# Key preparation of a cross-attention kernel: maxima products as pairs of 64-row halves, a ring of two bank pairs, all key copies on ScalarE

**Trace summary.** How to read it: one execution, slowest core, us unless ns; L and a number is a source line. 1 busy time by engine, 2 the same in 40 slices (tenths; PEclk the granted TensorE clock), 3 DMA queues, 4 the chain that set the end, 5 groups by cost and what they waited for, 6 DMA issues and landing times. The chain is left out here.

```text
span 1489.3 us, 32944 instructions
## 1 busy us (share of the span) xinstructions
PE 1423.2 (96%) x13723; PEld 587.0 (39%) x13723; DVE 1214.6 (82%) x1672; ACT 1071.1 (72%) x1884; POOL 103.2 (7%) x230
## 2 busy tenths in 40 slices
PE   7999999899899899999999999999999999999976
PEld 3677878544555232232222222222322222222222
DVE  5666666556588999999999999999999999999025
ACT  1411212232345499999999999999999999999962
POOL 0000000000485100000000000000000000000010
PEclk9999999999999799999999999999999999999987
DMA  7722210210110000000000000000000000000000
GB/s 240 290 113 89 108 70 1 67 43 0 31 37 13 18 2 2 2 2 2 2 2 1 2 2 2 1 2 2 2 2 2 2 2 2 2 1 2 2 1 15
DMA packets 31838, 43.63 MB, mean 29 GB/s; under 512 B 4677, under 2 KB 27914, under 8 KB 30794
## 3 DMA queue, kind: packets, MB, share of 16 engines
q1 hardware_dynamic: 31690, 41.53, 8.1%
HBM read 41.00 MB, written 0.52 MB: 28 GB/s over the span
## 5 line engine op out<-in xcount | busy, mean ns | idle before, releaser
L1762 ACT ACTIVATE probs<-banks 128x512 f32<-128x512 f32 (+1 forms) x1632 | 876.4, 633 | 30.9 <-PE banks L1663 25.4
L1804 DVE TENSOR_REDUCE x_cmax<-banks 128x2 f32<-128x986 f32 x780 | 859.6, 1176 | 12.1 <-PE banks L1678 10.6
L1696 PE MATMUL banks<-probs,v_nat 128*9 128x256 f32 x6464 | 511.8, 384 | 2.9 <-ACT probs L1762 0.9
L1663 PE MATMUL banks<-x_qb,kT 64*128 64x512 bf16 (+1 forms) x1632 | 324.1, 379 | 3.6 <-ACT probs L1762 3.6
L1678 PE MATMUL banks<-kT,x_qa 64*128 64x493 bf16 x1560 | 300.6, 382 | 6.0 <-DVE x_cmax L1804 5.3
L1678 PEld LDWEIGHTS banks<-kT,x_qa 64*128 64x128 bf16 x1560 | 75.1, 93 | 338.9 <-DVE x_cmax L1804 263.4
L1663 PEld LDWEIGHTS banks<-x_qb,kT 64*128 64x128 bf16 (+1 forms) x1632 | 144.1, 94 | 99.8 <-ACT probs L1762 45.3
L1696 PEld LDWEIGHTS banks<-probs,v_nat 128*9 128x9 f32 x6464 | 96.9, 88 | 207.0 <-issue 180.1
L741 ACT ACTIVATE a_pr<-a_ms,a_nmax 128x6404 f32<-128x6404 f32 x8 | 45.1, 5641 | 130.4 <-DVE a_nmax L611 130.4
L544 PE MATMUL banks<-a_pT,a_ctx 128*128 128x128 f32 (+1 forms) x816 | 109.8, 278 | 3.4 <-DVE a_pT L668 3.4
L668 DVE COPY a_pT<-banks 128x512 f32<-128x512 f32 (+1 forms) x104 | 69.0, 670 | 53.9 <-PE banks L503 53.8
(11 more groups left out here) (280 smaller groups left out, 927.3 us busy)
## 6 DMA issues: line engine op xcount, KB each, us to landing
a_ms<-in_fside_1xSxS_dram SPq DMA_DIRECT2D x6, 3202.0 KB, 10.7
a_ms<-in_fside_1xSxS_dram SPq DMA_DIRECT2D x10, 512.0 KB, 5.0
a_chunk<-in_ctx_dram SPq DMA_DIRECT2D x12, 256.0 KB, 4.6
p_chunk<-in_ctx_dram SPq DMA_DIRECT2D x12, 256.0 KB, 3.0
a_ms<-in_fside_1xSxS_dram SPq DMA_DIRECT2D x1, 1154.0 KB, 7.0
m_w<-in_L_ffn_w_gate_dram SPq DMA_DIRECT2D x15, 64.0 KB, 1.8
m_w<-in_L_ffn_w_up_dram SPq DMA_DIRECT2D x15, 64.0 KB, 2.0
m_w<-in_L_ffn_w_down_dram SPq DMA_DIRECT2D x15, 64.0 KB, 2.0
```

The costliest lines, as they stand in the source:

```text
L1663: pe.matmul(bank[0:rows, :], kT[half, pair_of(u), kt * P:kt * P + rows], qb[half, u % 2, :], start=True, stop=True).then_inc(ring_ready, 1)
L1696: mm = pe.matmul(ps[ACC][at:at + HD + 1, first:first + n], vn[0:rows, kt, 2 * pair_of(u) + h, :], probs[0:rows, (u * KT + kt) % PB, h, fir ...
L1762: nc.scalar.activation(probs[0:rows, tile % PB, h, :], bank_of(item)[0:rows, :], ACT.Exp).then_inc(ring_done, 1)
L1804: nc.vector.tensor_reduce(cmax[:, u % 2, job // PIECES, job % PIECES, :], big[:, M_BANK + 2 * (n % 2):M_BANK + 2 * (n % 2) + 2, 0:PN], AX_ ...
```

**Old kernel.**

- three runs: 1495.42, 1495.33, 1489.84 us, median 1495.33
- profiled execution: 1491.04 us, span 1489.3 us
- mean granted TensorE clock: 0.983 of full speed
- busy share of the span: TensorE 96%, VectorE 82%, ScalarE 72%, GpSimd 7%
- products for unit 0's maxima reduced (L1371): 104 reductions from 402.3 to 497.6 us, median 691 ns
- stretch 402 to 498, waits: ScalarE's key copies for transposes 35.9 us; VectorE's reductions for products 14.3; ScalarE's value copy for VectorE's key copy 10.2; TensorE's projections for the value copy 3.2
- 440 to 448 us: of 8.00 us: TensorE 7.71 busy, VectorE 6.39, ScalarE 4.16, GpSimd 7.42; granted clock 1.00

**Computes.**

```python
kh = (k @ Wk.T + bk).reshape(B, Nkv, H, D).transpose(0, 2, 1, 3)   # Nkv 6404, 16 heads of 8
vh = (v @ Wv.T + bv).reshape(B, Nkv, H, D).transpose(0, 2, 1, 3)
attn = softmax(einsum('bhqd,bhkd->bhqk', qh, kh) * D ** -0.5)
```

**Change tried.** Products are issued once for two heads: two matmuls of 64 rows each, into two neighbouring banks, and one reduction takes both banks. Banks (0, 1) and (6, 7) form a ring of two places; four product pairs and one turned chunk take places of it in turn. The turned chunk is issued between the second and the third pair of a step. ScalarE copies all four key groups; its copy of the turned chunk comes after the second instead of the third. The first queries' projection moves from bank 6 to bank 1.

```diff
+    PAIR_BANKS = (0, 6)
+    TURN_BEHIND = 2
...
+        def turned_before(c):
+            return min(c + 5, CHUNKS) if c >= 0 else c + 5
+        def ring_of_tile(c, t):
+            return QT * c + t + (turned_before(c) if t >= TURN_BEHIND else turned_before(c - 1))
+        def ring_of_chunk(c):
+            return c if c < 4 else QT * (c - 4) + TURN_BEHIND + c
+        def wait_ring(eng, i):
+            for c in range(CHUNKS):
+                if ring_of_chunk(c) == i - 2:
+                    eng.wait_ge(chunkT_kept, c + 1)
+                for t in range(QT):
+                    if ring_of_tile(c, t) == i - 2:
+                        eng.wait_ge(piece_maxed, QT * c + t + 1)
...
             def turn_chunk(c):
...
+                wait_ring(pe, ring_of_chunk(c))
...
-            def piece(c, r):
-                if r == 0:
-                    pe.wait_ge(kT_kept[0], 3 * c + 1)
-                wait(pe, piece_maxed, ROWS_0 * c + r - 1)
-                n = width(c)
-                pe.matmul(ps[SBK + r % 2][:, 0:n], qa_flat[:, r * P:(r + 1) * P],
-                          kT[:, 0, c * BANK:c * BANK + n], start=True, stop=True).then_inc(piece_ready, 1)
+            def products(c, t):
+                if t == 0:
+                    pe.wait_ge(kT_kept, GROUPS * c + 1)
+                n, place = width(c), ring_of_tile(c, t)
+                wait_ring(pe, place)
+                for h in (1, 0):
+                    half = slice(SLOT * h, SLOT * h + SLOT)
+                    mm = pe.matmul(ps[PAIR_BANKS[place % 2] + h][:, 0:n], qa[half, h, t * P:(t + 1) * P],
+                                   kT[half, 0, c * BANK:c * BANK + n], start=True, stop=True)
+                mm.then_inc(piece_ready, 1)
             def step(s):
                 for k in range(ROWS_0):
-                    if 0 <= s < CHUNKS:
-                        piece(s, k)
+                    if 0 <= s < CHUNKS and k % 2 == 0:
+                        products(s, k // 2)
+                    if 0 <= s + 4 < CHUNKS and k == 2 * TURN_BEHIND - 1:
+                        turn_chunk(s + 4)
                     if 0 <= s + 1 < CHUNKS:
                         turn_keys(s + 1, k // 2, k % 2)
                     if 0 <= s + 3 < CHUNKS and k % 2 == 0:
                         project(s + 3, k // 2)
-                    if 0 <= s + 4 < CHUNKS and k == 5:
-                        turn_chunk(s + 4)
...
             def step(s):
-                for b in range(GROUPS - 1):
+                for b in range(GROUPS):
                     if 0 <= s + 1 < CHUNKS:
                         keep(s + 1, b)
-                    if b == 2 and 0 <= s + 4 < CHUNKS:
+                    if b == 1 and 0 <= s + 4 < CHUNKS:
                         keep_chunk(s + 4)
                 if 0 <= s + 3 < CHUNKS:
                     keep_v(s + 3)
...
-            keep(0, 3)
             for s in range(CHUNKS):
-                for r in range(ROWS_0):
-                    reduce_piece(s, r)
-                    if r == ROWS_0 - 2 and s + 3 < CHUNKS:
+                for t in range(QT):
+                    reduce_products(s, t)
+                    if t == QT - 2 and s + 3 < CHUNKS:
                         keep_k(s + 3)
-                if s + 1 < CHUNKS:
-                    keep(s + 1, 3)
```

More of the change, by code:

```diff
@@ L1125, in project_keys @@
     GT = BANK // P
-    KB, SBK = 4, 6
+    KB = 4
+    PAIR_BANKS = (0, 6)
+    TURN_BEHIND = 2
     GROUPS = PAIRS // 2
@@ L1142, in project_keys @@
         ident, identb = g["ident"], g["identb"]
-        qa_flat = qa[:, :, :].rearrange("p h q -> p (h q)")
         kv = g["big"][:, 2:4, :].rearrange("p b (j w d) -> p (b j) w d", w=2, d=D)
@@ L1150, in project_keys @@
         split_done = sem("p_split_done")
-        keys_turned, kT_kept = sem("p_keys_turned"), [sem("p_kT_kept_act"), sem("p_kT_kept_dve")]
+        keys_turned, kT_kept = sem("p_keys_turned"), sem("p_kT_kept")
         piece_ready, piece_maxed = sem("p_piece"), sem("p_maxed")
@@ L1167, in put_rows, with chunk_bank @@
             return [(0, GT, P)] if n == GT else [(0, n - 1, P), (n - 1, 1, KR)]
+        def turned_before(c):
[11 more added lines that the diff above has]
+                        eng.wait_ge(piece_maxed, QT * c + t + 1)
+        def chunk_bank(c):
+            return ps[PAIR_BANKS[ring_of_chunk(c) % 2]]
         @block.sync
@@ L1228, in turn_chunk @@
                 wait(pe, chunkT_kept, c - 1)
+                wait_ring(pe, ring_of_chunk(c))
                 for j, rows in enumerate(tiles_of(c)):
-                    mm = pe.transpose(ps[c % 2][:, j * P:j * P + rows], chunk[0:rows, c % 2, j, :],
+                    mm = pe.transpose(chunk_bank(c)[:, j * P:j * P + rows], chunk[0:rows, c % 2, j, :],
                                       ident[0:rows, 0:rows])
@@ L1253, in turn_keys @@
                         pe.wait_ge(split_done, c + 1)
[L1254 to L1257, removed]
+                    wait(pe, kT_kept, GROUPS * c + b - 1)
                 for j, rows in enumerate(tiles_of(c)):
@@ L1295, in _ @@
             norm.turn(pe, ps[7], ident)
-            queries.project(pe, ps[6], wT[:, 0, :])
+            queries.project(pe, ps[1], wT[:, 0, :])
             step(-1)
@@ L1308, in keep_chunk @@
                 wait(act, kv_ready, c - 1)
-                nc.scalar.activation(chunkT[:, c % 2, 0:n], ps[c % 2][:, 0:n], ACT.Copy).then_inc(chunkT_kept, 1)
+                nc.scalar.activation(chunkT[:, c % 2, 0:n], chunk_bank(c)[:, 0:n], ACT.Copy).then_inc(chunkT_kept, 1)
             def keep_v(c):
@@ L1324, in keep @@
                     ps[KB + b % 2][:, :].bitcast(BF16).rearrange("p (i n) -> p i n", i=2)[:, :, 0:n],
-                    ACT.Copy).then_inc(kT_kept[0], 1)
+                    ACT.Copy).then_inc(kT_kept, 1)
             def step(s):
-                for b in range(GROUPS - 1):
+                for b in range(GROUPS):
                     if 0 <= s + 1 < CHUNKS:
                         keep(s + 1, b)
-                    if b == 2 and 0 <= s + 4 < CHUNKS:
+                    if b == 1 and 0 <= s + 4 < CHUNKS:
                         keep_chunk(s + 4)
@@ L1359, in keep_k, with reduce_products @@
                 ins.then_inc(k_kept, 1)
[L1361 to L1372, removed]
+            def reduce_products(c, t):
+                dve.wait_ge(piece_ready, QT * c + t + 1)
+                first = PAIR_BANKS[ring_of_tile(c, t) % 2]
+                nc.vector.tensor_reduce(cmax[:, :, :].rearrange("p (h t) c -> p t h c", t=QT)[:, t, :, c],
+                                        g["big"][:, first:first + 2, 0:width(c)], AX_X, ALU.max).then_inc(piece_maxed, 1)
             norm.take_stats(link)
@@ L1380, in _ @@
             norm.keep_turned(dve, ps[7])
-            queries.keep(dve, ps[6], bias[:, 0:1, :])
+            queries.keep(dve, ps[1], bias[:, 0:1, :])
             keep_k(2)
-            keep(0, 3)
             for s in range(CHUNKS):
-                for r in range(ROWS_0):
-                    reduce_piece(s, r)
-                    if r == ROWS_0 - 2 and s + 3 < CHUNKS:
+                for t in range(QT):
+                    reduce_products(s, t)
+                    if t == QT - 2 and s + 3 < CHUNKS:
                         keep_k(s + 3)
-                if s + 1 < CHUNKS:
-                    keep(s + 1, 3)
 PATHS, DM = 9, D // 4
```

**Estimate beforehand.** TensorE paces the full steps, which stay at 2.77 + 5.1 + 0.3 = 8.2 us; the last four, paced by VectorE, gain some 3 us, less 0.5 at the start. Forecast 1492.5 us, 8 in 10 between 1486.5 and 1497.5.

**After the run.** The kernel needs nearly the same time, 0.46% less.

Twenty runs of each kernel: 1494.05 us median before, 1484.78 us after (1482.70 to 1491.96). The ratio is 0.9954, 95% interval 0.9940 to 0.9967: 6.9 us faster, with 4.9 to 9.0 us inside the interval. The forecast was 1492.5 us, a gain of 2.8.

The account below looks back on a forecast made before the run.

Parts of the forecast that it names:

- TensorE sets the pace in the full steps, and four pairs take 1.25 us from it: Nine full steps of key preparation: TensorE paces the 8.18 us step; four product slots instead of eight, 1.25 us less.
- The fourth key copy lands ahead of the value copy: Full steps, ScalarE: an added 1.02 us copy makes last to first projection 2.77 us, where it was 2.21.
- TensorE then needs 5.1 us for the rest of the step: Full steps, after the next chunk's first projection: 5.1 us of TensorE time, part of an unchanged 8.2 us step.
- the fourth product pair waits 0.3 us for the turned chunk's banks: Full steps: banks free 2.71 us after the turning began, against 2.36 us of TensorE work, so 0.3 us of waiting.
- Only the last four steps gain, 3 us: End of key preparation, paced by VectorE: steps of 5.8 us become about 4.7, some 3 us with the short last chunk.
- 0.5 us lost at the start: Start of key preparation: a loss of 0.5 us, taken off the 3 us gained in the last steps.
- The slower case, halves that do not overlap between transposes, 1503 us: Key preparation: 0.21 us for each of 52 pairs, 11 us in all; chance 0.07 of slower by over 0.5%.

**Why the forecast had the mechanism and was too small.**

The changed kernel is 6.9 us faster (ratio 0.9954, 0.9940 to 0.9967; medians 1494.05 and 1484.78 us). The forecast was 1492.5 us, a gain of 2.8, with a chance of 0.75 for "within 0.5%" and a range of 1486.5 to 1497.5. The ratio's gain, 0.46%, is within 0.5%, at its edge, and puts the time at 1488.5 us, inside the range; the median itself is 1.7 us under the low end.

The main cause of the outcome: the gain comes from the end of the key preparation, where VectorE's reductions set the pace, and not from its nine full steps, where TensorE's saving is eaten by a ScalarE copy put in front of the value copy. The stage, from the first key transposes to the maxima, went from 102.7 to 97.6 us: 1.0 us in nine steps, 4.4 us behind them, 0.3 us lost ahead. With only the order of the two ScalarE copies exchanged in the changed kernel, a step falls from 8.08 to 7.53 us and the kernel to 1481.12 us (ratio to before 0.9929, 0.9905 to 0.9953).

A step is the work from one chunk of 512 context rows to the next; a pair is the two 64-row products that now do the work of two 128-row ones; the ring is the two places, of two banks each, that pairs and turned chunks take by turns; the value copy is the one for which the next chunk's first projection waits. Point by point:

- *TensorE sets the pace in the full steps, and four pairs take 1.25 us from it.* The kind is right, the size was not: 0.92 us. Without its waits TensorE's work in a step went from 7.89 to 6.97 us, as each of the four products that are gone stood behind a projection, where it cost 0.21 us and not 0.31 (0.84 us for the four; the remaining 0.08 was not followed up). Of the 0.92 us, 0.76 came back as a longer wait for the value copy (1.05 us instead of 0.29) and 0.07 as a wait for banks, which leaves the 0.1 us by which a step became shorter. That the time of the products is on the path is shown by 128-row products in the same pairs: a step takes 8.67 us instead of 8.08, though one of four pairs hides in the wait, and the stage 103.3 us, 0.6 us more than before the change; without side-by-side halves there would be no gain (ratio 1.0010, 0.9996 to 1.0024). The Trainium skill, "TensorE: Matmul & The Clock Gate", part 3 on packing small matmuls, says that several small matmuls, each in its own tile of the array, run in it at the same time; the trace agrees, with 0.39 us for the two halves against 0.61 for two full products.
- *The fourth key copy lands ahead of the value copy: 2.77 us from the last projection of a chunk to the first of the next, instead of 2.21.* Measured 2.75. The closeness is in part luck: from the projection to the key copy it took 1.09 us, put at 1.00, and the copy held ScalarE 0.92 us, put at 1.02. The same copy moved to ScalarE in the kernel before made the distance 2.96 us, a step 8.94 instead of 8.18, and the kernel slower (ratio 1.0043, 1.0023 to 1.0063). With pairs and ring but the copy left on VectorE the distance is 2.20, and a step 7.74 us. So the move of the copy costs 0.34 us per full step of this kernel, though it takes work from VectorE.
- *TensorE then needs 5.1 us for the rest of the step, and the fourth product pair waits 0.3 us for the turned chunk's banks: 8.2 us with the 2.77.* Measured 8.08, and again two misses offset each other: the rest is 5.27 us, as the saving was smaller, and the wait 0.07. ScalarE's copy of 1.02 us is followed by the next one 0.92 us after its start (444.83 and 445.75), the pair starts 0.06 us after that copy's end and not 0.15, and TensorE's work beside it, put at 2.36 us, takes 2.49 (443.84 to 446.33), so the two almost meet. The Trainium skill, "ScalarE: Activation LUTs", under what a table load costs, has instructions in a row overlap by about 93 ns; the trace agrees with 0.10 us. The step as a whole is the smaller miss, 1 us over nine.
- *Only the last four steps gain, 3 us.* This is the term that was mis-sized most: 4.4 us. The 3 us count VectorE's own work behind its last addition of the bias to the keys, and that part is right: 16.3 us before, 13.5 after. What was left out is the stretch ahead of it, the first half of step 9, the last one that still projects keys. There the addition came 5.8 us after the step's first projection, and comes 4.1 us after it now. In the timelines TensorE issues pairs there in the place of twice as many products, and VectorE has two reductions between the projection and the addition where it had seven. In the kernel with pairs and ring but the fourth key copy left on VectorE this end takes 19.33 us, between 22.10 before and 17.67 in the changed one: 2.8 us go to the pairs and 1.7 to the copies that VectorE no longer makes.
- *0.5 us lost at the start.* 0.3 measured. The terms of the forecast, 3 less 0.5, give 2.5 us; the 2.8 that it states is 0.3 more than their sum.
- *The slower case, halves that do not overlap between transposes, 1503 us.* It did not happen, and its price was too high: in full 128-row form, where the two of a pair run one after the other, the stage grows by 5.7 us and not 11, as one pair of each step hides in the wait and the last steps, which VectorE paces, grow by 0.4 us only.

What remains: 6.9 us by the ratio, 5.1 us in the stage. The stage figures of all four experiments lie within the intervals of their ratios (6.2 against 6.4 us for the copies on ScalarE in the kernel before, 10.6 against 10.6 for the exchanged order), and so does the stage's 5.1 us. The other 1.8 us are not shown to belong to the change. The medians are 9.3 us apart, and the granted clock of TensorE may have a part in that: 16 of the 20 runs after lie at 1482.7 to 1486.7 us with a mean granted clock of 0.981 to 0.985, the other four at 1490.2 to 1492.0 with 0.977 to 0.979, and of 24 runs of the kernel before 16 had 0.980 or 0.981 and 1492.1 to 1495.4 us. Why runs after are more often at the higher mean was not tried.

**What to carry to other kernels.**

When work moves from a loaded engine to an idle one, look at what stands behind it in the receiving engine's order: here a copy of 1.02 us, moved to an engine with half its time free, made each step 0.34 us longer than leaving it where it was, because the copy that frees a single buffer stood behind it, and putting that one first gave 4.9 us over nine steps. Price removed work where it stands: a product behind a projection was worth 0.21 us, one between transposes 0.32. Count a stage in parts by what paces each: the part where the saved engine is not the limit shows nothing, and a few steps at the end gave 4.4 of the 5.1 us. And count each part from where the pace changes hands, not from where the busy engine's unbroken run begins.

**What the runs showed of the hardware.**

Two 64-row bf16 products of 512 columns side by side keep their price among transposes into 32 columns: with them on both sides a pair holds TensorE 0.32 us in the changed kernel (439.93 to 440.25), as a single 128-row product does in the kernel before (442.47 to 442.79).

TensorE's clock, ahead of the changed stage and at the end of the program, differed between executions of equal instructions. The stretch where the first chunks are turned, in the kernel before and in the changed one (stretch, length, busy us and count of TensorE, its weight loads, VectorE, ScalarE and GpSimd, granted clock, DMA share, GB/s):

```profile
384.00:386.00 2.00, 1.25 (x6) 1.28 (x7) 1.65 (x9) 0.13 (x1) 1.18 (x3) 0.68 0.00 0
386.00:388.00 2.00, 2.00 (x8) 1.49 (x7) 0.26 (x2) 1.73 (x3) 1.72 (x4) 0.50 0.40 120
```
```profile
384.00:386.00 2.00, 1.38 (x9) 1.15 (x10) 1.53 (x10) 0.96 (x2) 1.49 (x4) 1.00 0.00 0
386.00:388.00 2.00, 1.84 (x9) 1.30 (x8) 0.28 (x1) 1.61 (x3) 1.41 (x3) 1.00 0.85 254
```

In the kernel before, where the clock is 0.50, that is 1.2 GHz, from 385.0 us on, the eight transposes of the first two chunks took 1.94 us from 384.75; in the changed one, at 1.00, they took 1.06 from 384.37. In the last stage the lower clock fell to the changed kernel (windows of equal time, in which it is 4.9 us further into the stage), first the kernel before, then the changed one:

```profile
1464.00:1467.00 3.00, 2.49 (x18) 1.44 (x17) 1.39 (x3) 1.55 (x3) 0.00 (x0) 1.00 0.00 0
1467.00:1470.00 3.00, 3.00 (x10) 1.00 (x10) 2.40 (x17) 0.10 (x1) 0.00 (x0) 1.00 0.00 0
```
```profile
1464.00:1467.00 3.00, 3.00 (x5) 1.15 (x4) 0.75 (x7) 0.00 (x0) 0.00 (x0) 0.50 0.02 5
1467.00:1470.00 3.00, 2.50 (x8) 0.54 (x7) 0.41 (x1) 1.88 (x2) 0.00 (x0) 0.50 0.00 0
```

From the first output bias on ScalarE to the end that stage took 46.0 us in the one and 50.0 in the other, with the same instructions. The first exponential of the stage behind the key preparation is 6.8 us earlier in the changed kernel's profiled execution (502.0 against 508.8). Of these, 1.9 us are lost up to that output bias and 4.0 in the last stage, so that 0.9 is left in its span (1488.4 against 1489.3 us). In the four experiments the last stage took 45.2 to 50.2 us.
